# Attention projections over zero-padded 128-row chunks, with a shared block for the remaining query and key channels

### What does this kernel compute?

```python
qkv = (x @ w_qkv.T).reshape(b, n, 3, H, D).transpose(2, 0, 3, 1, 4)   # C = 192, H = 12, D = 16
Q, K, V = (qkv[0], qkv[1], qkv[2])
Q = Q / D ** 0.5
Kl = K.reshape(b, H, M, n // M, D).mean(axis=-2)                      # M = 64 landmarks
Ql = Q.reshape(b, H, M, n // M, D).mean(axis=-2)
kernel1 = softmax(einsum('bhnd,bhmd->bhnm', Q, Kl))
kernel2 = softmax(einsum('bhmd,bhld->bhml', Ql, Kl))
kernel3 = softmax(einsum('bhmd,bhnd->bhmn', Ql, K))
SV = kernel1 @ iterative_inv(kernel2) @ (kernel3 @ V)
SV = SV.transpose(0, 2, 1, 3).reshape(b, n, c)
out = SV @ w_proj.T + b_proj + V.transpose(0, 2, 1, 3).reshape(b, n, c)
```

### What does the change do?

The second chunk of 64 channels gets 64 rows of zeros below it, in the weights (`wT`, `pT`) and in the transposed activations (`xT`, `svT`), so that every projection matmul runs over 128 rows. The output blocks of the query and key projection go from four to three: the first 128 query channels, the first 128 key channels, and one block with the remaining 64 query and 64 key channels. The copies from PSUM go from two to four on ScalarE, one of which moves rows 64 to 127 to rows 0 to 63. Rows 64 to 127 of the second chunk of `qT` and `kk` are set to zero once, at the start. All zeroing is done by VectorE ahead of the attention, with a semaphore `padding_ready`.

```diff
-        wT = fb("wT", [P, 2, 256 + 256 + C])
+        wT = fb("wT", [P, 2, 3 * P + C])
...
             def copy_qk(l, i):
                 act.wait_ge(a_qk_psum, now(l, i))
-                act.activation(qT[l][:, :, :], bank[l][1][:, 0:2 * P].rearrange("p (a n) -> p a n", a=2), ACT.Copy, scale=D ** -0.5).then_inc(a_queries, 1)
-                act.activation(kk[l][:, :, 0:P], bank[l][1][:, 2 * P:4 * P].rearrange("p (a n) -> p a n", a=2), ACT.Copy).then_inc(a_keys, 1)
+                act.activation(qT[l][:, 0, :], bank[l][1][:, 0:P], ACT.Copy, scale=D ** -0.5)
+                act.activation(qT[l][0:64, 1, :], bank[l][1][0:64, 2 * P:3 * P], ACT.Copy, scale=D ** -0.5).then_inc(a_queries, 1)
+                act.activation(kk[l][:, 0, 0:P], bank[l][1][:, P:2 * P], ACT.Copy)
+                act.activation(kk[l][0:64, 1, 0:P], bank[l][1][64:128, 2 * P:3 * P], ACT.Copy).then_inc(a_keys, 1)
...
-            dve.memset(wT[:, :, C:256], 0.0)
-            dve.memset(wT[:, :, 256 + C:512], 0.0)
+            dve.memset(wT[64:128, 1, :], 0.0)
+            dve.memset(pT[64:128, 1, :], 0.0)
+            for l in range(2):
+                for t in (xT[l], qT[l], svT[l]):
+                    dve.memset(t[64:128, 1, :], 0.0)
+                dve.memset(kk[l][64:128, 1, :], 0.0).then_inc(padding_ready, 1)
             dve.wait_ge(weights_transposed, 1)
             for k in range(2):
                 rows = P if k == 0 else 64
-                dve.tensor_copy(wT[0:rows, k, 0:512].rearrange("p (a n) -> p a n", a=2)[:, :, 0:C],
-                                bank[0][2 * k][0:rows, 0:384].rearrange("p (a n) -> p a n", a=2)).then_inc(weights_ready, 1)
-                dve.tensor_copy(wT[0:rows, k, 512:704], bank[0][2 * k + 1][0:rows, 0:C]).then_inc(weights_ready, 1)
+                qk = bank[0][2 * k][0:rows, 0:2 * C].rearrange("p (a n) -> p a n", a=2)
+                dve.tensor_copy(wT[0:rows, k, 0:2 * P].rearrange("p (a n) -> p a n", a=2), qk[:, :, 0:P]).then_inc(weights_ready, 1)
+                dve.tensor_copy(wT[0:rows, k, 2 * P:3 * P].rearrange("p (a n) -> p a n", a=2), qk[:, :, P:C]).then_inc(weights_ready, 1)
+                dve.tensor_copy(wT[0:rows, k, 3 * P:3 * P + C], bank[0][2 * k + 1][0:rows, 0:C]).then_inc(weights_ready, 1)
...
             def project_qk(l, i):
                 pe.wait_ge(a_rowsT, now(l, i))
-                for t in range(4):
+                for t in range(3):
                     mm(bank[l][1][:, P * t:P * t + P], wT[:, 0, P * t:P * t + P], xT[l][:, 0, :], start=True, stop=False)
-                    last = mm(bank[l][1][:, P * t:P * t + P], wT[0:64, 1, P * t:P * t + P], xT[l][0:64, 1, :], start=False, stop=True)
+                    last = mm(bank[l][1][:, P * t:P * t + P], wT[:, 1, P * t:P * t + P], xT[l][:, 1, :], start=False, stop=True)
                 last.then_inc(a_qk_psum, 1)
 
             def project_v(l, i):
-                mm(bank[l][2][:, 0:C], xT[l][:, 0, :], wT[:, 0, 512:704], start=True, stop=False)
-                mm(bank[l][2][:, 0:C], xT[l][0:64, 1, :], wT[0:64, 1, 512:704], start=False, stop=True).then_inc(a_v_psum, 1)
+                mm(bank[l][2][:, 0:C], xT[l][:, 0, :], wT[:, 0, 3 * P:3 * P + C], start=True, stop=False)
+                mm(bank[l][2][:, 0:C], xT[l][:, 1, :], wT[:, 1, 3 * P:3 * P + C], start=False, stop=True).then_inc(a_v_psum, 1)
...
             def project_out(l, i):
                 pe.wait_ge(a_attendedT, now(l, i))
                 mm(bank[l][3][:, 0:C], svT[l][:, 0, :], pT[:, 0, :], start=True, stop=False)
-                mm(bank[l][3][:, 0:C], svT[l][0:64, 1, :], pT[0:64, 1, :], start=False, stop=True).then_inc(a_projected_psum, 1)
+                mm(bank[l][3][:, 0:C], svT[l][:, 1, :], pT[:, 1, :], start=False, stop=True).then_inc(a_projected_psum, 1)
```

More of the change, by code:

```diff
@@ L208, in build @@
         (identity_ready, masks_ready, memsets_done, type_rows_ready, weights_transposed, weights_ready, b1_ready,
-         phi_squared, phi_summed, phi_sums_guarded, phi_rooted, phi_steps) = sems(
+         phi_squared, phi_summed, phi_sums_guarded, phi_rooted, phi_steps, padding_ready) = sems(
             "identity_ready masks_ready memsets_done type_rows_ready weights_transposed weights_ready b1_ready "
-            "phi_squared phi_summed phi_sums_guarded phi_rooted phi_steps")
+            "phi_squared phi_summed phi_sums_guarded phi_rooted phi_steps padding_ready")
         (a_tokens_placed, a_row_stats, a_row_mean_var, a_row_var_eps, a_row_rstd, a_embedded, a_embedding_normed,
@@ L1389, in _ @@
             last.then_inc(phi_summed, 1)
-            pe.wait_ge(weights_ready, 6)
+            pe.wait_ge(weights_ready, 8)
+            pe.wait_ge(padding_ready, 2)
             pe.wait_ge(b1_ready, 1)
```

### What does the profiler show before the change?

The page is one execution under the profiler, slowest core; times in us unless marked ns, Lnnn a source line. Parts: engine busy times, 40 slices in busy tenths (PEclk is TensorE's granted clock), DMA queues, the critical chain, the costliest instruction groups (busy, mean ns, idle before and its releaser), DMA issues.

```text
span 1470.1 us, 23986 instructions
## 1 busy us (share of the span) xinstructions
PE 1226.8 (83%) x7498; PEld 1063.0 (72%) x7498; DVE 1012.9 (69%) x2249; ACT 729.4 (50%) x1559; POOL 311.7 (21%) x382
## 2 busy tenths in 40 slices
PE   3678988889888888888747656469999999999997
PEld 1567777777777777777635444359999899899996
DVE  1777666577776666776458667457778677787774
ACT  1155555455555555556525535435455455545542
POOL 7111011001110101010023333233232232332320
PEclk9799999899999999999969979879999999999998
DMA  8000000000000000000001532567666666586642
GB/s 187 1 1 1 1 1 0 0 0 0 0 0 0 0 0 0 0 1 1 1 0 43 157 100 93 168 182 186 174 180 174 166 178 173 138 204 184 172 122 65
DMA packets 120104, 112.23 MB, mean 76 GB/s; under 512 B 11424, under 2 KB 109536, under 8 KB 118240
## 3 DMA queue, kind: packets, MB, share of 16 engines
q1 hardware_dynamic: 119264, 109.85, 27.8%
q0 software_dynamic: 768, 1.57, 0.4%
HBM read 76.27 MB, written 22.54 MB: 67 GB/s over the span
## 4 chain that ended last, share of the span: by engine, by line
PE 36%; DVE 7%; issue 3%; ACT 3%; POOL 2%; DMA 1%; SPq 0%; DVEq 0%; POOLq 0%; ACTq 0%
PE ps L1714 10%; PE ps L1715 4%; PE ps L1694 3%; PE ps L1729 3%; PE ps L1696 3%; PE ps L1695 3%; PE ps L1697 3%; PE ps L1698 3%; DVE lg L1243 1%; DVE mx L1236 1%; DMA slots_dram<-slr 1%; DVE dw_lo L1272 1%; DVE dw L1257 1%; DVE ze L1249 1%; POOL rrn L522 1%
## 5 line engine op out<-in xcount | busy, mean ns | idle before, releaser
L809 ACT ACTIVATE hraw<-ps,b1T 128x512 f32<-128x512 f32 x192 | 132.3, 689 | 208.8 <-PE ps L1698 188.2
L652 ACT ACTIVATE gbd<-g 64x192 f32<-64x192 f32 x384 | 138.9, 362 | 190.7 <-DVE g L1016 103.4
L1714 PE MATMUL ps<-w_hl,h_hi 128*128 128x384 f32 x768 | 229.6, 355 | 4.4 <-DVE eo L1334 4.3
L1352 DVE TENSOR_TENSOR h_lo<-hraw,h_hi 128x512 fp32r<-128x512 f32 x192 | 145.7, 760 | 75.3 <-ACT h_hi L814 74.3
L1476 PE MATMUL ps<-g,gbd 128*128 128x128 f32 x1152 | 161.5, 291 | 38.4 <-ACT gbd L652 37.8
L1715 PE MATMUL ps<-w_hl,h_lo 128*128 128x192 f32 x768 | 192.7, 251 | 0.0
L1476 PEld LDWEIGHTS ps<-g,gbd 128*128 128x128 f32 x1152 | 143.6, 195 | 65.1 <-ACT gbd L652 51.4
L1483 PE MATMUL ps<-tt,ybd 128*128 128x128 f32 x1152 | 152.7, 283 | 10.6 <-DVE tt L1005 10.6
L1714 PEld LDWEIGHTS ps<-w_hl,h_hi 128*128 128x128 f32 x768 | 144.5, 188 | 15.4 <-DVE eo L1334 5.2
L1483 PEld LDWEIGHTS ps<-tt,ybd 128*128 128x128 f32 x1152 | 139.4, 193 | 20.5 <-DVE tt L1005 17.9
L1715 PEld LDWEIGHTS ps<-w_hl,h_lo 128*128 128x128 f32 x768 | 146.4, 191 | 6.9
(11 more groups left out here) (232 smaller groups left out, 2496.0 us busy)
## 6 DMA issues: line engine op xcount, KB each, us to landing
w2raw<-in_L_ffn_w_dram SPq DMA_DIRECT2D x32, 576.0 KB, 6.2
w1raw<-in_L_ffn_w_dram SPq DMA_DIRECT2D x32, 384.0 KB, 3.9
w1raw<-in_L_ffn_w_dram SPq DMA_DIRECT2D x64, 192.0 KB, 4.6
eog<-eo SPq DMA_DIRECT2D x128, 96.0 KB, 2.3
comb_dram<-cwT SPq DMA_DIRECT2D x16, 512.0 KB, 3.2
slots_dram<-slm SPq DMA_DIRECT2D x4, 2048.0 KB, 7.7
xsm<-slots_dram SPq DMA_DIRECT2D x32, 256.0 KB, 3.4
xsm<-slots_dram SPq DMA_DIRECT2D x64, 128.0 KB, 3.2
```

The lines of the kernel that those rows point to most:

```text
L652: act.activation(half(gbd[l], q)[:, pairs(c), M * q:M * q + M], half(g[l], q)[:, pairs(c), 0:M], ACT.Copy).then_inc(a_state_bd, 1)
L809: act.activation(hraw[t % 2][:, :], ps[:, t % 2, :], ACT.Gelu, bias=b1T[:, bass.ds(n, 1)]).then_inc(c_gelu, 1)
L1352: dve.tensor_tensor(h_lo[t % 3][:, :], hraw[t % 2][:, :], h_hi[t % 3][:, :].bitcast(F32), ALU.subtract).then_inc(c_hidden_low, 1)
L1714: mm(ps[:, 2 + a, 0:2 * C], h_hi[t % 3][:, rows], w2_hl[q][:, k, :], start=(k == 0), stop=False)
```

### How long did it take before?

| | before |
|---|---|
| median of 3 runs | 1469.46 us (1469.13 to 1476.45) |
| span of the profiled execution | 1470.1 us |
| TensorE matmul busy | 1226.8 us, 83% of the span |
| TensorE weight load busy | 1063.0 us, 72% |
| VectorE busy | 1012.9 us, 69% |
| ScalarE busy | 729.4 us, 50% |
| GpSimd busy | 311.7 us, 21% |
| granted TensorE clock, 100 to 740 us | 0.99 of full speed |

### Did it help?

Change in run time: -1.0%.

The changed kernel takes 1455.57 us (median of 5 runs, 1453.69 to 1458.12). Five runs of the kernel before gave 1469.46 us (1465.37 to 1477.64). The ratio is 0.990, with a 95% interval of 0.9871 to 0.993: 13.9 us less.

A forecast was written before the change was run, and what follows sets the result against it. It took each phase as bound by the inverse's chain over TensorE, ScalarE and VectorE, with the projection in it; 1.4 us times 15 phases, 21 us, plus about 2 us in the lead-in, gave 1447 us, 1436 to 1456 in 8 of 10 cases.

The forecast's parts named there:

- That the projection on TensorE ends the wait: Step 0 of the inverse, each phase: times_T starts at 375.84 us, behind the projection, though tt is written at 374.18.
- The price of alternating rows: Query and key projection: 0.21 us a pass against 0.118 in times_T, read as the cost of switching 128 and 64 rows.
- 1.15 us saved in a phase at full clock: Inverse, step 0: with the shorter projection, state_next starts at 375.67 us for 376.82, 1.15 us a phase.
- One phase in four with a half-clock start, gaining 2.1 us, and the others at full clock: Attention phases: where TensorE starts at half clock, the projection's 4.07 us become 1.9, saving 2.1; one phase in four taken so.
- About 2 us in the lead-in: Lead-in ahead of the attention phases: about 2 us saved, added to 21 us from 15 phases.
- The extra copies on ScalarE falling in its waiting, and the value projection ending ahead of another wait: Attention phases: two more ScalarE copies fit its waiting; cheaper value and output projections mostly end ahead of another wait.

### Why the gain was smaller than predicted

The prediction was about 22 us, to 1447 us; measured were 13.9 us, to 1455.57 us, 0.4 us inside the upper end of its range. That it lies inside is luck, as the sum had no term for what took the rest. The main cause of the measured outcome: the change shortens the query and key projection, which ends the wait for the next step of the inverse in each phase of the attention, and nearly half of what that is worth was lost again, because in the changed kernel TensorE's clock is granted at half at the start of nearly every phase. With six more matmuls a phase, whose results are overwritten and which fill the place where TensorE idled, the clock stays at 1.00; so filled, the kernel before took 1466.67 us and the changed one 1440.86: 25.8 us apart, where without the filling it was 13.9 us.

- **That the projection on TensorE ends the wait: right.** In the kernel before, times_T of step 0 stood behind the projection although its own operand had been there for 1.7 us (375.84 - 374.18).
- **The price of alternating rows: right.** A float32 matmul of two passes took 0.42 us wherever its neighbour had the other height, 64 or 128 rows, and 0.22 us in a row of matmuls over 128. With the padding alone, filled likewise, the kernel took 1441.09 us, as fast as with the whole change (1440.86); with the shared block alone 1457.32 us, against 1466.67 with neither. The padding is the change, and the quarter of the matmuls that the shared block saves was hidden behind the wait for `tt`, the operand that VectorE writes for times_T. The Trainium skill, in "TensorEngine Tiling (Array Packing)", section "Key Properties", says that "Changing tiling mode (not just tile) drains the TensorE"; the 0.2 us more per matmul in this trace agree with that. The Trainium skill also states, in "TensorE: Matmul & The Clock Gate", section "LDWEIGHTS (loading the stationary operand)", that a load's time goes with its columns and not with its rows; the trace agrees, with 0.29 us for two loads of 64 rows and 0.30 us for two of 128.
- **1.15 us saved in a phase at full clock: mis-sized, 1.57 us measured.** The sum went as far as VectorE's update of the inverse's state (`state_next`), which was to start as soon as two additions ahead of it end. With the filling in both, the first state_next starts 4.72 us after the start of the squares of step 0 for 5.75 us, which is 1.03 us and near the 1.15 of the sum. The sum stopped there. Behind it the second half no longer waits for TensorE either (two in 0.71 us, where one wait of 0.27 us had stood between them), so the query landmarks `ql` start 1.40 us earlier after the squares (5.35 for 6.75). The last 0.17 us come later in the phase.
- **One phase in four with a half-clock start, gaining 2.1 us, and the others at full clock: the step that failed.** It took the clock of the kernel before over to the one after. Three phases of before had such a start behind the lead-in, and these became 2.5 us shorter on average (45.67, 41.82 and 42.82 us, then 40.9 to 41.0). But in the changed kernel 14 of 16 phases begin at half clock (mean over the attention 0.96 for 0.99; the first phase, which does so in every kernel here, is not counted), and such a phase takes 40.95 us, only 0.3 us less than one of before at full clock, where the sum had 1.15. The projection itself came out there near the forecast (1.78 us for an estimate of 1.9), in part by luck: the squares take 2.63 us for 1.52, so that only the first two of its six matmuls fall into the half clock, for an estimate of seven of its twelve passes.
- **What the half clock costs: 1.24 us a phase** (40.95 - 39.71). After the squares the landmarks start 6.28 us on for 5.35, which is 0.93 us. Then VectorE's landmark products meet GpSimd's in another order and take 2.90 us for 2.62 (0.32 + 1.64 + 0.94 against 1.11 + 1.10 + 0.41). Over 14 phases that is 17 us; by the medians the kernel gained 14.7 us from the filling.
- **About 2 us in the lead-in: 1.2 us** in the two profiled executions (the second `ql` starts at 83.37 us for 84.57). No run took it apart.
- **The extra copies on ScalarE falling in its waiting, and the value projection ending ahead of another wait: borne out as far as the runs go.** Three blocks with four copies took 39.71 us a phase, four blocks with two copies 39.80; behind the four copies ScalarE still waits 0.23 us for VectorE in the changed kernel, and 1.04 us with the filling. Behind the value projection times_T waits for `tt` in both filled kernels, 0.22 us before the change and 0.35 us with it.

What stays open is why the fall comes in nearly every phase of the one kernel and in few of the other. The idle time ahead of the squares is about the same in all: 1.92 to 2.01 us without a weight load in the phases of either that then ran at half clock, and as much in phases of before that ran at full clock, as in this line of its timeline (start us, busy us, weight loads of the squares, [idle before, releaser]):

```profile
159.73 1.52 PEld L1476 LDWEIGHTS ps<-g,gbd 128*128 128x128 f32 x12 [1.93 <-ACT gbd L652]
```

So its length alone does not decide. In the changed kernel the half-clock stretches lie as far apart as its phases (40.96 us for 40.95); in the kernel before they lie 44.37 and 208.21 us apart, with phases of 41.28. Whether the length of the phase is what picks them was not tried. That filling the idle time to 0.54 us ends the fall in both is shown, in the kernel before at an unchanged 41.28 us a phase.

### What carries over to other kernels?

Where float32 matmuls of two heights alternate on a path that others wait for, pad the shorter one to 128 rows with zeros: it costs no more passes and takes away 0.2 us a matmul here. After any change to a phase that repeats, read the granted clock again, phase by phase: here a phase that became shorter met a fall of the clock in 14 of 16 turns where the longer one had met it in 3. Matmuls that only fill TensorE's idle time can then be worth more than the matmuls that were saved: the filling gave 14.7 us here, and the quarter of the matmuls saved by the shared block 0.2 us beside the padding.

### What did the runs show of the hardware that was not expected?

- In the changed kernel the clock was granted at half in 14 of 16 phases, each time at the first squares, before which TensorE had loaded no weights for 1.92 to 2.01 us; with the same place filled to 0.54 us there was no such stretch between 100 and 700 us. About the same idle time (1.93 us) was followed by full clock in other phases of the kernel before.
- VectorE's product for the landmarks, 128x512 float32, took 1.10 us in one order and 1.64 us in the other, and the sum for `ql`, 128x128, between 0.28 and 1.38 us. Each of the longer ones began while a product of GpSimd ran and ended a fixed time behind it: the 128x512 product 0.54 us behind (329.09 for 328.55, in the changed kernel) or 0.55 us (322.65 for 322.10, with the filling), `ql` 0.15 us (378.96 for 378.81, in the kernel before). The 0.28 us were taken where GpSimd's product began after `ql`. That looks like VectorE waiting for GpSimd; no run took GpSimd's products away to show it.
